# Folding butterfly factors into dense weights with 32x32 products instead of block-diagonal 128x128 matrices

### What does this kernel compute?

```python
def butterfly(y, weights, dim):          # 10 stages, dim = 1024
    for stage in range(weights.shape[0]):
        s = 2 ** stage
        nb = dim // (2 * s)
        yr = y.reshape(*lead, nb, 2, s)
        a, b = yr[..., 0, :], yr[..., 1, :]
        w = weights[stage].reshape(nb, s, 2, 2)
        na = w[..., 0, 0] * a + w[..., 0, 1] * b
        nb2 = w[..., 1, 0] * a + w[..., 1, 1] * b
        y = jnp.stack([na, nb2], axis=-2).reshape(*lead, dim)
    return y

h = tok(x)                                # patches @ W_proj.T + b + pos
h = h + attn(layernorm(h))                # weights = sigmoid(sum_f alpha sin(2 pi sim/freq + phi)), normalised
f = einsum('bsd,dh->bsh', layernorm(h), W_exp) + b_exp      # 256 -> 1024
f = gelu(butterfly(f, up_weights) + up_bias)
y = einsum('bsh,hd->bsd', butterfly(f, down_weights), W_con) + b_con   # 1024 -> 256
out = h + y + down_bias
```

### What does the change do?

Three folds (up_low, down_high, down_low) no longer use block-diagonal matrices. The grown factors themselves are the stationary operand, one 32x32 block at a time: 32 products a fold, on the rows of one of four 32-row bands, with an output of 32 partitions by 256 or 257 columns. The four products of one step use four different bands and four different PSUM banks, and the same 32 output partitions. ScalarE and VectorE therefore no longer place up_low, down_high and down_low. up_high stays block-diagonal; its last growing step now writes straight into its matrices on VectorE. The up_low fold runs in two rounds of four banks, in front of the third layer-norm transpose. down_high takes its four banks at once. down_low runs whole behind the output projection. The layouts of w_exp, the factors and the DRAM rows follow.

```diff
-    names += [("fold", 0, blk) for blk in range(6)] + [("lnT", 0, 2)] + [("fold", 0, blk) for blk in range(6, NB)]
+    names += [("fold", 0, r, g) for r in range(2) for g in range(DIAG)] + [("lnT", 0, 2)]
...
-    names += [("val", 0, 0), ("val", 0, 1)] + [("down", c) for c in range(2)]
-    names += [("val", 1, 0), ("oT", 0), ("val", 1, 1), ("oT", 1), ("ub",), ("down", 2), ("down", 3)]
+    names += [("val", 0, 0), ("val", 0, 1)]
+    names += [("val", 1, 0), ("oT", 0), ("val", 1, 1), ("oT", 1), ("ub",)] + [("down", g) for g in range(DIAG)]
...
-            sp.dma_start(w_con[:, :, :], down_dram.ap().rearrange("(b p) e -> p b e", p=P))\
-              .then_inc(loaded["down_back"], 16)
+            for g in range(DIAG):
+                sp.dma_start(w_con[g * SPAN:(g + 1) * SPAN, :, :], down_back[g]).then_inc(loaded["down_back"], 16)
...
-            def fold_up_low(blk):
-
-                b = open_turn(pe, "fold", 0, blk)
-                close_turn(pe.matmul(b[:, 0:E + 1], matrix("up_low", blk), w_exp[:, blk, :], start=True, stop=True),
-                           "fold", 0, blk)
-
-            def fold_down_high(c):
-
-                b = open_turn(pe, "fold", 1, c)
-                for j in range(2):
-                    ins = pe.matmul(b[:, j * E:(j + 1) * E], matrix("down_high", 2 * c + j), w_con[:, 2 * c + j, :],
-                                    start=True, stop=True)
-                close_turn(ins, "fold", 1, c)
+            def fold_up_low(r):
+
+                tiles = [open_turn(pe, "fold", 0, r, g) for g in range(DIAG)]
+                for j in range(4):
+                    for g in range(DIAG):
+                        rows, blk = slice(g * SPAN, (g + 1) * SPAN), 4 * r + j
+                        ins = pe.matmul(tiles[g][j * SPAN:(j + 1) * SPAN, 0:E + 1], final_growth("up_low")[rows, blk],
+                                        w_exp[rows, blk, :], start=True, stop=True, skip_group_check=True)
+                        if j == 3:
+                            close_turn(ins, "fold", 0, r, g)
+
+            def fold_down(h, names):
+
+                tiles = [open_turn(pe, *name) for name in names]
+                for r in range(2):
+                    for j in range(4):
+                        for g in range(DIAG):
+                            rows, blk = slice(g * SPAN, (g + 1) * SPAN), 4 * r + j
+                            ins = pe.matmul(tiles[g][j * SPAN:(j + 1) * SPAN, r * E:(r + 1) * E],
+                                            final_growth(h)[rows, blk], w_con[rows, blk, :],
+                                            start=(r == 0), stop=True, skip_group_check=True)
+                            if r == 1 and j == 3:
+                                close_turn(ins, *names[g])
...
             ln_turn(0, 0)
             ln_turn(0, 1)
             pe.wait_ge(loaded["w_exp"], 16)
-            pe.wait_ge(diag_ready["up_low"], DIAG)
-            for blk in range(6):
-                fold_up_low(blk)
+            pe.wait_ge(grow_step["up_low"], HALF)
+            for r in range(2):
+                fold_up_low(r)
             ln_turn(0, 2)
-            for blk in range(6, NB):
-                fold_up_low(blk)
...
             for vp in range(2):
                 values(0, vp)
-            pe.wait_ge(loaded["down_back"], 16)
-            pe.wait_ge(diag_ready["down_low"], DIAG)
-            for c in range(2):
-                fold_down_low(c)
             pe.wait_ge(weights_ready, 2)
...
             fold_up_bias()
-            for c in range(2, 4):
-                fold_down_low(c)
+            pe.wait_ge(loaded["down_back"], 16 * DIAG)
+            pe.wait_ge(grow_step["down_low"], HALF)
+            fold_down("down_low", [("down", g) for g in range(DIAG)])
...
-            place_matrices("up_low")
             act.wait_ge(loaded["small"], 16)
             act.wait_ge(consts, CONSTS)
             for tt in range(2):
                 drain_ln(tt)
-            for blk in range(6):
-                drain_up_low(blk)
+            for r in range(2):
+                for g in range(DIAG):
+                    drain_up_low(r, g)
             drain_ln(2)
-            for blk in range(6, NB):
-                drain_up_low(blk)
-            place_matrices("down_high")
...
-            for c in range(2):
-                drain_down(c)
             drain_turned()
             drain_up_bias()
-            for c in range(2, 4):
-                drain_down(c)
+            for g in range(DIAG):
+                drain_down(g)
...
             for r in range(HALF):
-                grow("up_high", r)
+                if r < HALF - 1:
+                    grow("up_high", r)
                 grow("down_low", r)
...
+            def grow_matrices():
+
+                _, f, src = growth("up_high", HALF - 1)
+                dve.wait_ge(diag_cleared, 1)
+                dve.wait_ge(grow_step["up_high"], HALF - 1)
+                for g in range(DIAG):
+                    rows = slice(g * SPAN, (g + 1) * SPAN)
+                    dst = diag_up[rows, :, g].rearrange("p a (n k) -> p a n k", n=2)
+                    dve.tensor_tensor(dst, f[rows], src[rows], ALU.mult).then_inc(diag_ready, 1)
...
-            place_matrices("up_high")
-            place_matrices("down_low")
+            grow_matrices()
             fraction(0)
```

More of the change, by code:

```diff
@@ L160, in build @@
         grown = {h: [sb(f"grown_{h}{k}", P, NB * SPAN >> k) for k in range(2)] for h in HALVES}
-        diag = {h: sb(f"diag_{h}", P, NB, DIAG, SPAN) for h in HALVES}
+        diag_up = sb("diag_up", P, NB, DIAG, SPAN)
         w_up = sb("w_up", P, EC, HID)
@@ L209, in build @@
         grow_step = {h: sem(f"{h}_grow_step") for h in HALVES}
-        diag_ready = {h: sem(f"{h}_ready") for h in HALVES}
+        diag_ready = sem("diag_ready")
         hid_ready = sem("hid_ready")
@@ L300, in _ @@
             up_rows = up_dram.ap().rearrange("(h l b) e -> l h (b e)", l=DIAG, b=NB)
-            down_rows = down_dram.ap().rearrange("(h l b) e -> l h (b e)", l=DIAG, b=NB)
-            for blk in range(NB):
-                wait_drained(sp, "fold", 0, blk)
+            down_rows = down_dram.ap().rearrange("(h j b) e -> j h (b e)", j=DIAG, b=NB)
+            down_back = down_dram.ap().rearrange("(g b p) e -> g p b e", g=DIAG, b=NB)
+            for r in range(2):
+                for g in range(DIAG):
+                    wait_drained(sp, "fold", 0, r, g)
             sp.dma_start(up_dram.ap().rearrange("(b p) e -> p b e", p=P), half_up[:, :, :]).then_inc(up_stored, 16)
@@ L449, in out_proj, with matrix @@
                         ins.then_inc(o_summed, 1)
-            def matrix(h, blk):
-                return diag[h][:, blk].rearrange("p g c -> p (g c)")
+            def matrix(blk):
+                return diag_up[:, blk].rearrange("p g c -> p (g c)")
             def keep_clock(products):
                 for _ in range(products):
-                    pe.matmul(held[1][:, E:E + P], matrix("down_low", 0), matrix("down_low", 1), start=True, stop=True)
-            def fold_up_low(blk):
-                b = open_turn(pe, "fold", 0, blk)
-                close_turn(pe.matmul(b[:, 0:E + 1], matrix("up_low", blk), w_exp[:, blk, :], start=True, stop=True),
-                           "fold", 0, blk)
@@ L466, in fold_down_high @@
-            def fold_down_high(c):
-                b = open_turn(pe, "fold", 1, c)
-                for j in range(2):
-                    ins = pe.matmul(b[:, j * E:(j + 1) * E], matrix("down_high", 2 * c + j), w_con[:, 2 * c + j, :],
-                                    start=True, stop=True)
-                close_turn(ins, "fold", 1, c)
+                    pe.matmul(held[1][:, E:E + P], matrix(0), matrix(1), start=True, stop=True)
+            def fold_up_low(r):
[7 more added lines that the diff above has]
+                            close_turn(ins, "fold", 0, r, g)
@@ L478, in fold_up_high @@
                     ins = pe.matmul(b[:, j * P:(j + 1) * P], w_exp[:, blk, ek * P:(ek + 1) * P],
-                                    matrix("up_high", blk), start=True, stop=True)
+                                    matrix(blk), start=True, stop=True)
                 close_turn(ins, "up", ek, c)
@@ L484, in fold_up_bias @@
                 for blk in range(NB):
-                    ins = pe.matmul(b[:, blk:blk + 1], matrix("up_high", blk), w_exp[:, blk, E:E + 1],
+                    ins = pe.matmul(b[:, blk:blk + 1], matrix(blk), w_exp[:, blk, E:E + 1],
                                     start=True, stop=True)
                 close_turn(ins, "ub")
[L489 to L494, removed]
             def hidden(m):
@@ L539, in _ @@
             pe.wait_ge(loaded["w_con"], 16)
-            pe.wait_ge(diag_ready["down_high"], DIAG)
-            for c in range(4):
-                fold_down_high(c)
+            pe.wait_ge(grow_step["down_high"], HALF)
+            fold_down("down_high", [("fold", 1, g) for g in range(DIAG)])
```

(25 more changed lines are left out.)

### What did one profiled run look like?

One profiled execution on the slowest core, in us unless ns is written; L12 is line 12 of the kernel. 1 busy time (PEld: TensorE's weight loads), 2 busy tenths in 40 slices (PEclk: granted clock), 3 DMA queues, 4 the chain that ended last, 5 costly groups with the idle time before them and its releaser, 6 DMA issues.

```text
span 123.5 us, 1989 instructions; the slowest of 8 cores (110.9 to 123.5 us)
## 1 busy us (share of the span) xinstructions
PE 98.0 (79%) x568; PEld 71.2 (58%) x568; DVE 53.9 (44%) x154; ACT 49.1 (40%) x98; POOL 47.1 (38%) x74
## 2 busy tenths in 40 slices
PE   2879169999840699980099999999799997999990
PEld 3756046866620588950055474555479796677770
DVE  5015174455099666899869330112129533000002
ACT  0000008688901977799997621010000240622210
POOL 7930441153894999999699000000002200000000
PEclk9999955999998559996555555555555569999999
DMA  3997999979926800945500000000000010000002
GB/s 24 256 231 144 288 325 362 229 128 307 167 61 168 173 0 0 223 122 142 197 3 0 0 0 0 0 0 0 0 5 0 1 1 0 0 0 8 0 0 96
DMA packets 6544, 11.30 MB, mean 92 GB/s; under 512 B 1669, under 2 KB 5030, under 8 KB 6022
## 3 DMA queue, kind: packets, MB, share of 16 engines
q1 hardware_dynamic: 6534, 11.18, 37.0%
HBM read 8.78 MB, written 2.40 MB: 91 GB/s over the span
## 4 chain that ended last, share of the span: by engine, by line
PE 46%; DMA 15%; SPq 9%; issue 9%; DVE 9%; ACT 5%; POOL 4%; DVEq 0%; POOLq 0%; ACTq 0%
DMA f_down_low<-in_down_low 15%; SPq L275 9%; PE bank L417 8%; PE bank L422 8%; PE bank L499 6%; PE bank L506 6%; PE bank L492 6%; PE bank L446 5%; DVE acc L931 3%; PE bank L485 3%; PE bank L332 2%; PE bank L458 2%; ACT v_main L597 2%; POOL n L799 2%; DVE diag_up_high L849 1%
## 5 line engine op out<-in xcount | busy, mean ns | idle before, releaser
L791 POOL TENSOR_SCALAR u<-s,inv_freq,turns 128x288 f32<-128x288 f32 (+1 forms) x20 | 17.9, 904 | 1.5 <-DVE n L916 1.5
L417 PE MATMUL bank<-v_main,acc 128*36 128x68 f32 x64 | 10.7, 323 | 6.7 <-ACT v_main L597 6.7
L341 PE MATMUL bank<-w_tok,xT 128*96 128x256 f32 x36 | 11.0, 469 | 5.4 <-DMA xT<-in_x 5.2
L417 PEld LDWEIGHTS bank<-v_main,acc 128*36 128x36 f32 x64 | 6.7, 166 | 13.2 <-issue 13.2
L757 POOL TENSOR_TENSOR rstd<-var,half_pow 96x3 f32<-96x3 f32 x2 | 1.7, 862 | 28.8 <-DVE var L873 28.8
L931 DVE SCALAR_TENSOR_TENSOR acc<-n,small,acc 128x288 f32<-128x288 f32 (+1 forms) x24 | 11.7, 541 | 0.8 <-ACT n L638 0.6
L341 PEld LDWEIGHTS bank<-w_tok,xT 128*96 128x96 f32 x36 | 6.9, 201 | 8.9 <-issue 6.3
L470 PE MATMUL bank<-w_con,diag_down_high 128*128 128x256 f32 x16 | 6.3, 562 | 5.8 <-ACT s L597 5.8
L422 PE MATMUL bank<-v_rest,acc 32*36 32x136 f32 x32 | 10.6, 433 | 0.0
L638 ACT ACTIVATE n<-n 128x648 f32<-128x648 f32 x10 | 7.5, 747 | 7.7 <-DVE n L916 7.7
L916 DVE SCALAR_TENSOR_TENSOR n<-n,u 128x648 f32<-128x648 f32 x10 | 8.4, 844 | 4.3 <-POOL n L799 4.2
(11 more groups left out here) (110 smaller groups left out, 167.8 us busy)
## 6 DMA issues: line engine op xcount, KB each, us to landing
w_exp<-in_w_exp SPq DMA_DIRECT2D x1, 1028.0 KB, 15.1
up_scratch<-half_up SPq DMA_DIRECT2D x1, 1028.0 KB, 9.9
w_exp<-up_scratch SPq DMA_DIRECT2D x4, 257.0 KB, 4.7
w_attn<-in_w_attn SPq DMA_DIRECT2D x2, 512.0 KB, 17.1
w_con<-in_w_con SPq DMA_DIRECT2D x1, 1024.0 KB, 15.3
down_scratch<-half_down SPq DMA_DIRECT2D x4, 256.0 KB, 4.0
w_con<-down_scratch SPq DMA_DIRECT2D x1, 1024.0 KB, 5.5
xT<-in_x SPq DMA_DIRECT2D x3, 288.0 KB, 6.9
```

The costliest lines, as they stand in the source:

```text
L341: ins = pe.matmul(b[0:TT, 0:E], xT[:, tt, k, :], w_tok[:, k, :], start=(k == 0), stop=(k == KC - 1))
L417: pe.matmul(out, acc[:, hg, par * MAIN + img * TOK:par * MAIN + (img + 1) * TOK], v_main[:, img, 2 * hg + par, :].rearrange("p (h w) -> p ...
L791: pool.tensor_scalar(u[:, c % 2, columns], s[:, hg, columns], inv_freq[:, f:f + 1], turns[:, at:at + 1], ALU.mult, ALU.add).then_inc(u_oth ...
```

### How fast was the old version?

| | value |
|---|---|
| time, median of 3 (lowest to highest) | 116.18 us (115.28 to 116.4) |
| profiled execution: span of the slowest core (core 2) | 123.5 us |
| spans of all cores in it | 110.9, 112.2, 123.5, 112.0, 112.5, 111.0, 118.6, 119.5 us |
| mean granted TensorE clock, core 0, core 2 | 0.892, 0.765 |
| busy on core 2: PE, DVE, ACT, POOL | 98.0, 53.9, 49.1, 47.1 us |

### What did the forecast say?

Three stretches were taken to set the end: the path to the first scores, the sine series, and PE from the first value product on. For a slow core -1.3 + 0.7 = about -0.6 us, giving 115.6 us, range 113.3 to 118.8.

### What happened to the run time?

New time over old: 1.034, so slower.

The changed kernel took 120.98 us (median of 4 runs, 119.24 to 121.34) against 116.29 us before (median of 4; lowest 115.28). The ratio is 1.034, with a 95% interval of 1.021 to 1.047: slower, and above the forecast range of 113.3 to 118.8 us. The profiled execution took 120.89 us; its cores had spans of 115.5 to 119.1 us.

What follows compares the result with a forecast made beforehand.

Steps and rivals of the forecast that it cites:

- the clock in the value products: Between the value products: the 3.48 us half fold leaves; half clock then covers more value products, costing 0.7 us.
- The sum: Whole kernel, for a slow core: -1.3 us from the front plus 0.7 us from the values, about -0.6 us.
- net near 0: Values and tail together: half fold of 3.48 us leaves, 0.7 us clock cost, 1.9 us more fold behind output projection.
- The price of a fold: Each fold on PE: four times the instructions, four bands running at once, so unchanged at 3.8 us.
- The front: Up to the first scores: projections start 3 us late, VectorE placing disappears; -1.3 us on core 2, 0 to +3 elsewhere.
- 3.0 - 2.3: Front: projections 3 us late, against 2.3 us between VectorE's first rounding (36.4) and copies (38.75) that disappear.
- The tail: Behind the output projection: 1.9 us more fold before the transpose that had waited 0.60 us for h1; keep-clock products then bind.
- The strongest rival that I named: Score path: bands overlap poorly, or second-round gap and ScalarE's drains hold scores back 3 us; 118.8 us; slower overall 0.30.

### Why was the prediction wrong?

**Main cause of the measured outcome.** TensorE's granted clock (1.00 is full speed, 0.50 is half). The block-diagonal folds were long runs of 128x128 products, and they stood in three places where they put the clock back to full or kept it there: in front of the q and k projections, between the value products of the two head groups, and in front of the transpose of h. The change turned them into short bursts of 32x32 products and took the middle one away. With the change the time went from 116.29 to 120.98 us (ratio 1.034, interval 1.021 to 1.047). With dense products of no use added in these three places, and the change otherwise whole, it was 115.54 us against 115.84 us for the kernel before (ratio 0.998, interval 0.994 to 1.002). Added one after the other, the places gave ratios of 1.024 (between the values), 1.010 (and the front) and 0.998 (and the tail). Only the sum of the three is clear of noise by the intervals; each single step has an interval that overlaps with the one before it (1.021 to 1.047, 1.018 to 1.031, 1.001 to 1.019, 0.994 to 1.002). For the single steps the traces stand in: 23.3 to 23.8 us from the first value product to the end of the output projection with the added products and 25.4 to 27.2 us without, projections of 4.1 us instead of 5.6 to 7.0, and 4.9 us from the transpose of h to the first hidden product on all cores instead of 6.0 to 6.4 on three.

**The step that failed: the clock in the value products.** I reckoned that the half fold of 3.48 us leaves this stretch at a cost of 0.7 us, "because the half clock then covers more value products". That took the clock's return as given, fold or no fold, as if time and a busy PE brought it. But before, it came during the dense half fold or within 1.6 us behind it, on seven of eight cores. Without the fold there the half clock covered all of the value products on all eight cores, at 0.66 us a pair of instructions instead of 0.42. On a core that had its clock back before, -3.5 us of fold and +0.7 us of clock should have made the stretch 2.8 us shorter; it became 2.8 us longer (from the first value product to the end of the output projection 23.3 us, the mean of five such cores before, and 26.1 us, the mean of all eight after). That is a miss of 5.6 us, and the kernel took 5.4 us more than I had forecast (120.98 against 115.6 us).

With the fold moved behind the output projection and nothing else changed, still as 128x128 products, the kernel took 123.04 us (lowest 122.04; 115.25 for the kernel before beside it), a ratio of 1.065 (1.046 to 1.084): the move alone does this damage. The changed kernel's 1.034 (1.021 to 1.047) is less, though the intervals just touch. A reason for it can be read in the traces: where the half clock reached into the last fold, the fold took 2.38 us as tiles and 6.0 to 6.3 us as dense products.

**The sum.** It was made for the wrong core and isn't clean. I worked it out on core 2 of the profiled execution, which was at half clock from the first value product to behind the last fold and so had no clock to lose there; its span even fell, from 123.5 to 118.9 us. I then added it to the median of 116.2 us, which stands for executions whose slowest core has a span of about 114 us. The sum also counts the 0.7 us twice: -3.5, +0.7 and +1.9 us, -0.9 us together, had already been called "net near 0".

**The price of a fold.** I took a fold as unchanged at 3.8 us, four products at once. It measured 1.50 us at full clock, 2.5 times faster: 64 instructions at 23 ns each, where 16 instructions of 128x128 had taken 0.23 us each. So a tile instruction goes ten times as often as a dense one, and there are four times as many. The Trainium skill, page "TensorE: Matmul & The Clock Gate", section "Part 3: Packing small matmuls — row/col tiling", has a measured 10.6 times for sixteen tiles of 32x32; the trace here agrees, 0.23/0.023 = 10. This miss alone would have made the kernel faster than forecast, so it is not what made it slower.

**The front.** I had the q and k projections begin 3 us late, since the third layer-norm transpose stands behind the whole first fold and ScalarE's drains. They began at 26.2 us on average, 0.6 us later than before (25.6), as the fold was so short. But they ran at half clock for most of their length, 5.6 to 7.0 us instead of 4.12, and ended 2.6 us late. So the lateness was about what I had written, for a reason that I had not named: this was luck. With dense products added in the front they took 4.12 us again. Some of the lateness was won back behind them, as I had expected: the first value product came only 1.0 us later on average (61.8 against 60.8 us). On core 2 I had reckoned -1.3 us, of which 3.0 - 2.3 explains +0.7 and the rest of 2.0 us had no price of its own; it measured -0.4 us (61.26 against 61.64). VectorE was through with placing at 36.1 us there instead of 38.75, but the rounds of the sine series then went at GpSimd's pace of 3.04 us in both kernels, and only 0.4 us of the 2.7 arrived.

**The tail.** I had 1.9 us more fold in front of the transpose of h and nothing net. Where the clock was full this held, since the tile fold took 1.50 us and h1 (the residual sum behind the attention, from VectorE) still came 0.92 us later than PE: 4.0 us from the output projection to the transpose, as before. What was missing is the clock again, on three cores. On two of them it had not come back by the fold, which took 2.38 us, and these two were the slowest (118.9 and 119.1 us); on the third it fell again behind the fold. The stretch from the transpose of h to the first hidden product took 6.0 to 6.4 us on these three, and up to 7.8 us with only the four dense products between the values added, instead of 4.9.

**The strongest rival that I named** (the bands overlap badly, or the scores come 3 us late, 118.8 us) was the wrong one, and its time was too low. No rival spoke of the clock, though the clock lines of the page lay open: in one and the same execution core 0 had gone from the first value product to the end of the output projection in 23.3 us and core 2, at half clock all the way, in 30.7.

The Trainium skill, page "TensorE: Matmul & The Clock Gate", section "Part 1: The HAM clock gate", says that "the default state is throttled, and activity releases the throttle". The trace agrees for the dense products: 0.50 in front of the old half fold, 1.00 behind it (core 0 before). It differs for the value products: in the changed kernel they kept PE busy, with the output projection begun, for 14.25 of 15 us at a clock of 0.51. Here the measurement decides: a PE that the profile shows as busy need not be one that gets its clock back.

What stays open: why the 32x32 fold, put back between the values, brought the clock back on three cores of eight and not on the other five (it is shorter than the dense products as well as narrower, and no run separates the two); whether in the front and in the tail it was the dense shape that held the clock or that the added products filled PE's waits (1.53 and 0.92 us on core 0); and why even before the change a single core sometimes missed the return (core 2 of the profiled execution, span 123.5 us, with the dense half fold in it).

### What carries over to other kernels?

Before you shrink or move TensorE work, look at the granted clock in front of it and behind it: if the clock rises there, the work pays for its neighbours too, and its price is its own time less what they gain. A few products of no use, put in the same place, test it cheaply; here eleven of them, 128x128 by 256 columns, turned a ratio of 1.034 into 0.998. Products of 32x32 were a real saving of PE time (a fold of 3.8 us in 1.5), and all of it and more was lost in what ran behind them. And make the sum for a core of a typical execution: a slow one may already have lost what the change costs the others.

### What did the runs show of the hardware that I had not expected?

- Sixty-four 32x32 fp32 instructions of 256 columns, with four row bands and successive column bands, took 1.50 us at full clock: 23 ns each, ten times the rate of 128x128 ones (0.23 us each). At half clock they took 2.38 us.
- Value products with 36 output partitions, nearly back to back with one group of transposes from 61.7 to 81.9 us on core 0 of the changed kernel, took 0.66 us a pair of instructions to the end (granted clock 0.50 to 0.51); four 128x128 products of 256 columns (3.65 us) put among them had 1.00 behind them on eight cores of eight, and sixty-four 32x32 instructions (2.38 us) on three of eight.
- In 8 of 26 executions the kernel before took 123.7 us or more instead of 115 to 116. In the seven of them whose spans are on record by core, one or two cores had 121 to 125 us at a mean clock of 0.72 to 0.79, and most others 111 to 115 us. In the traced one core 2 did not get its clock back in the value products at all, and cores 6 and 7 got it back only to 0.81, at 0.47 us a pair of instructions instead of 0.42.
